# Attention with three single PSUM banks per pass, and a weight subtraction in four pieces

### Which function is being tuned?

```python
# layer 0 attention: ALiBi bias and causal mask
scores = jnp.einsum('bhqd,bhkd->bhqk', q, k) / jnp.sqrt(jnp.float32(HD))
scores = scores + bias
scores = jnp.where(causal, scores, jnp.finfo(scores.dtype).min)
attn = jax.nn.softmax(scores, axis=-1)
ctx = jnp.einsum('bhqk,bhkd->bhqd', attn, v)
...
# layer 1 attention: LoRA projections, no mask
scores = jnp.einsum('bhqd,bhkd->bhqk', q, k) * SCALE
attn = jax.nn.softmax(scores, axis=-1)
...
# both layers
x = x + 0.5 * ffn(_layernorm(x)); x = x + attn(_layernorm(x)); x = x + 0.5 * ffn(_layernorm(x))
```

### What does the change do?

- The first pass writes three single banks in turn (the two of pair_a and one of pair_b) instead of two; the second pass writes the other three banks of pair_b in turn, half by half, instead of two pairs. The exponential of a unit becomes two instructions of half the width, each with its own count.
- In layer 0 the first pass has no mask matmul any more. VectorE adds a mask tile from SBUF, negates and takes the minimum in one instruction with a second operand and an output tile. The second pass keeps its mask matmuls, behind all products of the slot.
- The statistics of the next layer normalisation move from slots 1 and 4 to slots 7 and 9 (ahead of adding the output product), its transposes from slots 6 and 14 to 13 and 15.
- In the expert stages the subtraction for one tile of weights becomes four instructions of a quarter of the columns; the last one counts.

The diff is cut to its core; the other places only replace the index modulo 2 by modulo RING, which is 3, and load the new mask tile.

```diff
...
 OUT_SLOTS = (7, 9)
-LN_SLOTS = (6, 14)
+LN_SLOTS = (13, 15)
...
                     pool.wait_ge(w_hi_made, n + 1)
-                    pool.tensor_tensor(w, raw[:, n % RING, 0:width(n)], hi.bitcast(F32),
-                                       ALU.subtract).then_inc(w_split, 1)
+                    step = width(n) // 4
+                    for at in range(0, width(n), step):
+                        c = slice(at, at + step)
+                        ins = pool.tensor_tensor(w[:, c], raw[:, n % RING, c], hi[:, c].bitcast(F32), ALU.subtract)
+                    ins.then_inc(w_split, 1)
...
         if causal:
-            mask_in = sb("mask_in", [P, 3, P], F32)
-            mask = sb("mask", [P, 3, P], BF16)
+            mask_in = sb("mask_in", [P, 2, P], F32)
+            mask = sb("mask", [P, 2, P], BF16)
+            ahead = sb("ahead", [P, S], F32)
+            masked = sb("masked", [P, RING, S], BF16)
...
-        banks = [sh.pair_a[:, 0], sh.pair_a[:, 1]]
-        ps_scores = sh.pair_b
+        banks = [sh.pair_a[:, 0], sh.pair_a[:, 1], sh.pair_b[0][:, 0]]
+        ps_scores = [sh.pair_b[0][:, 1], sh.pair_b[1][:, 0], sh.pair_b[1][:, 1]]
...
+        def score_unit(m, u, half):
+            return 2 * (B_UNITS * m + u) + 1 - half
...
-                    if unit >= 2:
-                        pe.wait_ge(a_taken, unit - 1)
-                    return banks[unit % 2]
+                    if unit >= RING:
+                        pe.wait_ge(a_taken, unit - RING + 1)
+                    return banks[unit % RING]
...
                     rows = slice(64 * half, 64 * half + K_MAX)
-                    return pe.matmul(out[:, 0:end], stack[0][rows, b % 2, 2 * g + pair, q * P:(q + 1) * P],
-                                     stack[1][rows, b % 2, 2 * g + pair, 0:end], start=True, stop=not causal)
...
-                def max_masked(unit, n):
-                    q = n // 2
-                    return pe.matmul(banks[unit % 2][:, q * P:k_end(q)], mask[:, 0], mask[:, 1], start=False, stop=True)
...
-                def scores_free(m, u):
...
-                    if u == 0:
+                    pe.matmul(out[:, 0:end], stack[0][rows, b % 2, 2 * g + pair, q * P:(q + 1) * P],
+                              stack[1][rows, b % 2, 2 * g + pair, 0:end], start=True, stop=True).then_inc(a_full, 1)
+                def scores(m, u, half):
+                    b, g, k, pair = m // G, m % G, u // 2, u % 2
+                    n = score_unit(m, u, half)
+                    if u == 0 and half == 1:
                         pe.wait_ge(max_stacked, 64 * (m + 1))
-                    if B_UNITS * m + u >= 2:
-                        pe.wait_ge(b_taken, B_UNITS * m + u - 1)
...
-                def scores(m, u, half):
...
-                    b, g, k, pair = m // G, m % G, u // 2, u % 2
+                    if n >= RING:
+                        pe.wait_ge(b_taken, n - RING + 1)
...
                     rows = slice(64 * half, 64 * half + K_ALL)
-                    return pe.matmul(ps_scores[u % 2][:, half, lo:S], stack[1][rows, b % 2, 2 * g + pair, k * P:(k + 1) * P],
-                                     stack[0][rows, b % 2, 2 * g + pair, lo:S], start=True, stop=not causal)
...
-                def scores_masked(u, half):
-                    lo = q_start(u // 2)
-                    return pe.matmul(ps_scores[u % 2][:, half, lo:lo + P], mask[:, 0], mask[:, 2], start=False, stop=True)
+                    ins = pe.matmul(ps_scores[n % RING][:, lo:S], stack[1][rows, b % 2, 2 * g + pair, k * P:(k + 1) * P],
+                                    stack[0][rows, b % 2, 2 * g + pair, lo:S], start=True, stop=not causal)
+                    if not causal:
+                        ins.then_inc(b_full, 1)
+                def scores_masked(m, u, half):
+                    n, lo = score_unit(m, u, half), q_start(u // 2)
+                    pe.matmul(ps_scores[n % RING][:, lo:lo + P], mask[:, 0], mask[:, 1], start=False,
+                              stop=True).then_inc(b_full, 1)
...
                     b, g = m // G, m % G
-                    pe.wait_ge(b_taken, B_UNITS * m + 2 * k + 2)
+                    pe.wait_ge(b_taken, score_unit(m, 2 * k + 1, 0) + 1)
...
                             unit += 1
-                        scores_free(m, u)
...
                             max_rows(m2, n)
-                            first = max_scores(unit, m2, n, 0)
+                            max_scores(unit, m2, n, 0)
                             scores(m, u, 1)
-                            both = scores(m, u, 0)
-                            second = max_scores(unit + 1, m2, n, 1)
-                            if causal:
-                                first = max_masked(unit, n)
-                                scores_masked(u, 1)
-                                both = scores_masked(u, 0)
-                                second = max_masked(unit + 1, n)
-                            first.then_inc(a_full, 1)
-                            both.then_inc(b_full, 1)
-                            second.then_inc(a_full, 1)
+                            scores(m, u, 0)
+                            max_scores(unit + 1, m2, n, 1)
                         else:
+                            scores(m, u, 1)
                             scores(m, u, 0)
-                            both = scores(m, u, 1)
-                            if causal:
-                                scores_masked(u, 0)
-                                both = scores_masked(u, 1)
-                            both.then_inc(b_full, 1)
+                        if causal:
+                            scores_masked(m, u, 1)
+                            scores_masked(m, u, 0)
...
                     lo = q_start(k)
-                    n = B_UNITS * m + u
-                    act.wait_ge(b_full, n + 1)
-                    if n >= PROBS:
-                        act.wait_ge(pv_made, (n - PROBS) // 2 + 1)
-                    act.activation(probs[:, u % PROBS, :, lo:S], ps_scores[u % 2][:, :, lo:S], ACT.Exp,
-                                   scale=float(HD) ** -0.5).then_inc(b_taken, 1)
+                    if B_UNITS * m + u >= PROBS:
+                        act.wait_ge(pv_made, (B_UNITS * m + u - PROBS) // 2 + 1)
+                    for half in (1, 0):
+                        n = score_unit(m, u, half)
+                        act.wait_ge(b_full, n + 1)
+                        act.activation(probs[:, u % PROBS, half, lo:S], ps_scores[n % RING][:, lo:S], ACT.Exp,
+                                       scale=float(HD) ** -0.5).then_inc(b_taken, 1)
...
                             invert_den(m - 1)
-                        if t == 3 and b < B - 1:
+                        if t == OUT_SLOTS[0] and b < B - 1:
...
                         dve.wait_ge(a_full, unit + half + 1)
-                        dve.tensor_reduce(neg_max[:, m % 2, q, j:j + 1], banks[(unit + half) % 2][:, 0:k_end(q)], AX.X,
-                                          ALU.max, negate=True).then_inc(a_taken, 1)
+                        end, out, got = k_end(q), neg_max[:, m % 2, q, j:j + 1], banks[(unit + half) % RING][:, 0:k_end(q)]
+                        if causal:
+                            dve.tensor_tensor_reduce(out=masked[:, (unit + half) % RING, 0:end], in0=got, in1=ahead[:, S - end:S], scale=-1.0,
+                                                     scalar=-NEG, op0=ALU.add, op1=ALU.min,
+                                                     accum_out=out).then_inc(a_taken, 1)
+                        else:
+                            dve.tensor_reduce(out, got, AX.X, ALU.max, negate=True).then_inc(a_taken, 1)
...
                             split_max(m + 1)
+                        if b < B - 1 and t == OUT_SLOTS[0]:
+                            ln.stats(dve, (b + 2) % B, b + 2)
+                        if b < B - 1 and t == OUT_SLOTS[1]:
+                            ln.normalise(dve, (b + 2) % B, b + 2)
...
                         if b < B - 1:
-                            if t == 1:
-                                ln.stats(dve, (b + 2) % B, b + 2)
-                            if t == 4:
-                                ln.normalise(dve, (b + 2) % B, b + 2)
...
     ahead = np.arange(P)[None, :] > np.arange(P)[:, None]
-    a["masks"] = np.stack([np.eye(P), NEG * ahead, NEG * ahead.T], 1)
+    a["masks"] = np.stack([np.eye(P), NEG * ahead.T], 1)
+    a["ahead"] = np.concatenate([np.zeros((P, S - P)), NEG * ahead], 1)
...
         sel[j, HD, j] = 1.0

...
```

More of the change, by code:

```diff
@@ L1099, in _ @@
                     sp.dma_start(alibi[:], dram["alibi"]).then_inc(mask_loaded, 16)
+                    sp.dma_start(ahead[:], dram["ahead"]).then_inc(mask_loaded, 16)
                 for dst, src in ((wo, dram["wo"][layer]), (bo, dram["bo"][layer]), (den_sel, dram["den_sel"])):
@@ L1217, in max_scores @@
                     rows = slice(64 * half, 64 * half + K_MAX)
```

(38 more changed lines are left out.)

### What did one profiled run look like?

How to read it: one execution, slowest core, us unless ns; L and a number is a source line. 1 busy time by engine, 2 the same in 40 slices (tenths; PEclk the granted TensorE clock), 3 DMA queues, 4 the chain that set the end, 5 groups by cost and what they waited for, 6 DMA issues and landing times. The chain is left out here.

```text
span 1942.1 us, 28002 instructions
## 1 busy us (share of the span) xinstructions
PE 1530.1 (79%) x8876; PEld 1139.5 (59%) x8876; DVE 1021.4 (53%) x2314; ACT 744.7 (38%) x1167; POOL 520.9 (27%) x474
## 2 busy tenths in 40 slices
PE   4589945888888875989569989458888887878996
PEld 4579933444444365988467988323343433767995
DVE  5664544443434256645565644466656563565553
ACT  2334421333333432444243444105545456433441
POOL 2531354111111044322354131330111110352133
PEclk9689975888889877999688999668888999878998
DMA  4234435404040032343232352253131400322453
GB/s 168 98 96 155 134 99 62 64 4 66 2 65 2 2 116 83 128 153 107 97 113 68 115 166 74 60 67 50 18 53 15 61 7 2 104 96 72 145 155 103
DMA packets 104200, 157.58 MB, mean 81 GB/s; under 512 B 17216, under 2 KB 77904, under 8 KB 104064
## 3 DMA queue, kind: packets, MB, share of 16 engines
q1 hardware_dynamic: 85184, 109.11, 19.8%
q0 software_dynamic: 18880, 46.69, 10.2%
HBM read 75.39 MB, written 54.53 MB: 67 GB/s over the span
## 5 line engine op out<-in xcount | busy, mean ns | idle before, releaser
L1502 DVE TENSOR_REDUCE a_neg_max<-pair_a 128x1 f32<-128x512 f32 (+3 forms) x512 | 279.2, 584 | 170.8 <-PE pair_a L1223 119.2
L1423 ACT ACTIVATE a_probs<-pair_b 128x1024 f32<-128x1024 f32 (+3 forms) x256 | 218.9, 859 | 282.7 <-PE pair_b L1242 160.5
L1218 PE MATMUL pair_a<-a_k_stack,a_q_stack 62*128 62x512 f32 (+3 forms) x512 | 227.8, 490 | 114.9 <-DVE a_neg_max L1502 69.8
L1218 PEld LDWEIGHTS pair_a<-a_k_stack,a_q_stack 62*128 62x128 f32 x512 | 99.7, 208 | 271.2 <-issue 119.4
L408 POOL DMA_INDIRECT f_arena<-sorted_y,f_y_idx x128 | 123.2, 963 | 357.9 <-issue 189.5
L1237 PE MATMUL pair_b<-a_q_stack,a_k_stack 64*128 64x512 f32 (+3 forms) x512 | 173.1, 442 | 6.0 <-DMA a_q_stack<-a_max_lo 4.2
L396 POOL DMA_INDIRECT sorted_x<-rows,f_idx x128 | 127.3, 995 | 180.3 <-DVE f_idx L768 144.9
L68 PE MATMUL pair_a<-f_ws_hi,f_hid_hi 128*128 128x256 f32 x288 | 90.9, 316 | 62.9 <-DVE x L835 27.8
L68 PE MATMUL pair_b<-f_wr_hi,f_xt_hi 128*128 x384 | 137.4, 358 | 0.0
L1255 PE MATMUL bank<-a_probs,a_v_one 128*32 128x512 f32 (+3 forms) x1024 | 135.5, 605 | 2.1 <-ACT a_heads L1430 1.5
L1159 POOL TENSOR_TENSOR a_context<-a_heads,a_rden 128x512 f32<-128x512 f32 x32 | 40.9, 1277 | 358.0 <-ACT a_rden L1437 358.0
(11 more groups left out here) (216 smaller groups left out, 3593.9 us busy)
## 6 DMA issues: line engine op xcount, KB each, us to landing
f_arena<-sorted_x SPq DMA_DIRECT2D x192, 128.0 KB, 2.2
sorted_y<-f_hid SPq DMA_DIRECT2D x96, 256.0 KB, 2.1
f_arena<-in_routed SPq DMA_DIRECT2D x32, 608.0 KB, 3.7
sorted_x<-zero SPq DMA_DIRECT2D x64, 128.0 KB, 1.7
a_q_stack<-a_qk_hi SPq DMA_DIRECT2D x64, 128.0 KB, 4.2
a_k_stack<-a_qk_hi POOLq DMA_DIRECT2D x64, 128.0 KB, 4.4
f_arena<-in_shared SPq DMA_DIRECT2D x18, 384.0 KB, 3.5
a_q_stack<-a_qk_lo SPq DMA_DIRECT2D x32, 128.0 KB, 5.1
```

Source lines behind the costliest of these rows:

```text
L1218: return pe.matmul(out[:, 0:end], stack[0][rows, b % 2, 2 * g + pair, q * P:(q + 1) * P], stack[1][rows, b % 2, 2 * g + pair, 0:end], star ...
L1423: act.activation(probs[:, u % PROBS, :, lo:S], ps_scores[u % 2][:, :, lo:S], ACT.Exp, scale=float(HD) ** -0.5).then_inc(b_taken, 1)
L1502: dve.tensor_reduce(neg_max[:, m % 2, q, j:j + 1], banks[(unit + half) % 2][:, 0:k_end(q)], AX.X, ALU.max, negate=True).then_inc(a_taken, 1)
```

### How long did it take before?

| What | Value |
|---|---|
| Median of 3 runs | 1951.23 us |
| The profiled execution's own time | 1944.0 us |
| Its span | 1942.1 us |
| Granted TensorE clock, mean | 0.859 |
| TensorE busy | 1530.1 us (79%) |
| VectorE busy | 1021.4 us (53%) |
| ScalarE busy | 744.7 us (38%) |
| GpSimd busy | 520.9 us (27%) |

### Did it help?

The kernel now needs 6.4% less time.

The changed kernel takes 1827.93 us (median of 4 runs, 1826.0 to 1829.2) against 1952.26 us (median of 4) for the kernel before on the same chip: a ratio of 0.9364, with a 95% interval of 0.9331 to 0.9397.

The account below looks back on a forecast made before the run. The prediction took the loop from matmul to VectorE's reduction and back to the bank to bound the attention stages. Its terms, 70 + 26 - 10 = 86 us saved, gave 1866 us, range 1810 to 1922.

Parts of the forecast that it names:

- the third bank and the moved layer normalisation: Attention stages: 60% of the 114.9 us TensorE idled before matmuls for the maximum would go, about 70 us.
- the mask matmuls: First pass of the causal attention stage: dropping 256 mask matmuls, 102 ns of weight load each, saves 26 us of TensorE.
- ScalarE's exponential by halves: Second attention pass: two 512-wide exponentials add 33 us over 256 units, mostly in idle time; 10 us charged.
- the other side: Causal attention: two-source reduction takes twice 584 ns, the third bank can't hide it, VectorE bounds, about 1985 us; slower 0.09.
- the loop from first-pass matmul to VectorE's reduction and back to the bank: Both attention stages: this loop, not one engine's work, sets the time; a third bank lets TensorE run one reduction further ahead.
- The two-source reduction: Causal attention on VectorE: 0.1 us allowed for each of 256, 26 us, inside its 170.8 us of waiting.
- The split subtraction: Expert stages on GpSimd: shorter pieces free VectorE sooner, but TensorE hardly waits there, so zero gain.

### Why was the prediction right, and short of the gain?

The forecast was 1866 us, between 1810 and 1922: 70 us less for the third bank and the moved layer normalisation, 26 us less for the mask matmuls, 10 us more for ScalarE's exponential by halves, 86 us in all. Measured were 1827.93 us, 124 us less. (From 1951.23 us, 86 us less are 1865 us and not 1866; and for the 1985 us that it gave for the other side no working stands there.)

**The main cause.** The third bank of the first pass brought nearly all of the gain. With the banks alone changed, the kernel took 0.9471 of the time before (5.3% less, about 100 us); the whole change took 0.9364 (6.4% less, 124 us); with only the first pass set back to two banks it took 0.9810. With the mask kept on TensorE in both, the third bank took the kernel from 0.9927 to 0.9404 of the time before, and layer 0's attention from 408.2 to 345.3 us, 62.9 of the 64.0 us that the stage gained.

**The mechanism held.** The prediction said that the loop from first-pass matmul to VectorE's reduction and back to the bank sets the attention stages, and that a bank more cuts it. The runs bear that out: with two banks, and the rest of the change kept, the weight loads of the first pass had 216.9 us of idle time ahead of them, 82.2 us of it until a reduction of layer 1 ended; with three banks they had 103.4 + 47.2 us, 26.5 + 13.8 us of it so ended. The row of the two-bank kernel (weight loads, whole run; at the end the idle time and what ended it), then those of the changed kernel:

```profile
L1230 PEld LDWEIGHTS pair_a<-a_k_stack,a_q_stack 62*128 62x128 f32 x512 | 100.7, 207 | 216.9 <-DVE a_neg_max L1505 82.2 <-issue 55.6 <-DVEq L1492 32.9
```

```profile
L1242 PEld LDWEIGHTS pair_b<-a_q_stack,a_k_stack 64*128 64x128 f32 x512 | 85.1, 198 | 63.1 <-ACT a_probs L1419 39.9 <-DMA a_q_stack<-a_max_lo 16.1 <-issue 6.0
...
L1229 PEld LDWEIGHTS pair_a<-a_k_stack,a_q_stack 62*128 62x128 f32 x334 | 64.9, 206 | 103.4 <-issue 46.3 <-DVE a_neg_max L1504 26.5 <-DVEq L1491 16.5
...
L1229 PEld LDWEIGHTS pair_b<-a_k_stack,a_q_stack 62*128 62x128 f32 x178 | 36.2, 203 | 47.2 <-issue 19.8 <-DVE a_neg_max L1504 13.8 <-DVEq L1491 5.2
```

In the kernel before, the weight loads of the two passes had these rows:

```profile
L1218 PEld LDWEIGHTS pair_a<-a_k_stack,a_q_stack 62*128 62x128 f32 x512 | 99.7, 208 | 271.2 <-issue 119.4 <-ACT a_probs L1423 51.0 <-DVE a_neg_max L1502 38.8
...
L1237 PEld LDWEIGHTS pair_b<-a_q_stack,a_k_stack 64*128 64x128 f32 x512 | 76.1, 203 | 17.2 <-ACT a_probs L1423 6.4 <-DMA a_q_stack<-a_max_lo 5.5 <-issue 4.8
```

So the wait did not all go: ahead of the second pass's loads it rose from 17.2 to 63.1 us, 39.9 us of it until an exponential ended. Part of it passed from VectorE to ScalarE. These rows show what was waited for, but not what it cost, since a load can stand idle while the matmul ahead of it still runs: in the two-bank kernel one load came after 0.60 us of idle time, and its matmul after 0.28 us.

**The terms that were too small: 70 us for the third bank and the layer normalisation, less 10 us for ScalarE.** With all of the change but the mask, the kernel took 1826.7 us where the kernel before took 1943.24 us on the same chip: 116.5 us less, for which the prediction had 60 us. Its 70 us were 60% of the 114.9 us for which TensorE stood idle ahead of the first-pass matmuls, and as idle time they came out about right. In one trace of each of these two kernels, TensorE's idle time in the two attention stages (length less busy time) fell from 170.8 to 98.3 us, by 72.5 us. What the prediction had no term for is TensorE's busy time: with the same number of matmuls it fell from 656.9 to 609.8 us in these stages, by 47.1 us. The granted clock rose from 0.83 to 0.88 in layer 0 and from 0.85 to 0.90 in layer 1; the ratio of the clocks alone would cut the busy time by 324.3 x (1 - 0.83 / 0.88) + 332.6 x (1 - 0.85 / 0.90) = 36.9 us, an estimate. Where the other 10 us come from isn't shown, since ends of matmuls in the trace are modelled. The Trainium skill ("TensorE: Matmul & The Clock Gate", "Part 1: The HAM clock gate") says that the throttled rate is the default and that activity releases it. These rows agree in direction: less idle time stands with the higher clock.

The third bank by itself, two against three with the mask on TensorE and the rest of the change in both, took 44.7 us of idle and 64.1 us of busy time from the two stages. With two banks the rest had taken 27.8 us of idle time and added 17.0 us of busy time. The layer normalisation's part is small: with it back in its old slots the kernel took 0.9444 of the time before, 0.8% more than the changed kernel.

**The term that was not there: 26 us for the mask matmuls.** With three banks and the mask put back on TensorE the kernel took 0.9404 (0.9381 to 0.9427) of the time before, with the mask on VectorE 0.9364 (0.9331 to 0.9397). That is 0.4%, about 8 us, which these runs can't tell from nothing, and in the traces layer 0's attention takes 345.3 us with the 256 matmuls and 346.5 us without. With them, TensorE was idle for 41.8 us of that stage and had a granted clock of 0.88, without them 47.0 us and 0.84. The rows of the 1472 matmuls that are not masks add up to 380.1 us with them and to 399.6 us without (they overlap, so the sums are more than the stage): the matmuls that stayed became longer. With two banks only, the move is worth 30.7 us in that stage: the mask's place matters while VectorE is what the next matmul waits for, and the bank had taken most of that wait away already.

**The costs.** ScalarE's exponential by halves was charged with 10 us, out of 33 us that two instructions of half the width would add; its rows grew by 15.5 us (218.9 to 234.4 us). With two banks and the mask on TensorE, so that this, the moved layer normalisation and the split subtraction remained, the kernel was 0.7% faster than before, where the layer normalisation was worth 0.8% with three banks: if it is worth the same with two, no cost is left in the time. A wait is to be seen, though: the second pass's weight loads had 34.7 us of idle time there, 18.5 us of it until an exponential ended, against 17.2 and 6.4 us before. The two-source reduction was allowed 0.1 us; the trace shows 687 + 82 ns against 687 ns for the plain one of 512 columns in the same stage, so 0.08 us. That is far from double, which was the way in which the time would have ended on the other side. The split subtraction was put at zero; with one instruction the kernel took 0.9386 (0.9354 to 0.9418), not to be told from 0.9364.

So the sum was right in direction and in its range, and its closeness owes something to luck: 60 us stood for what measured 116.5 us, and 26 us for a mask that, with the bank in place, was worth about 8 us by the runs, not to be told from nothing. Without the 26 us it would have said about 1892 us, still in its range, but 64 us from the measured time where it was 38.

### What carries over to other kernels?

Where an engine waits for a buffer to come free, try one more buffer first, even if another ring has to give one up: here a fourth score bank was worth less than a third bank for the maxima. Don't price it by idle time alone: here the same matmuls were also busy for 47.1 us less, at a higher granted clock. The Trainium skill ("Perfetto Trace Analysis", "Matmuls" under "Optimizing Tensor Performance") gives the rule to rotate independent matmul groups through banks. Here a rotation over two wasn't enough where one reduction takes 0.68 us. Two remedies for one wait don't add: price each with the other in place. And work taken from TensorE is worth its time only if TensorE doesn't idle, or slow down, in its stead.

### What did the runs show of the hardware that had not been expected?

Fewer matmuls can mean a lower granted clock for those that stay. In layer 0's causal attention, with three banks for the first pass, the clock was 0.88 in both traces with the first pass's mask on TensorE (345.3 and 352.2 us) and 0.84 in all three traces without it (346.5, 348.6 and 345.8 us). With the masks, a stage of 1984 matmuls had 41.8 us idle; without, one of 1728 had 47.0 us. The granted clock has two levels, 1.2 and 2.4 GHz, and these are means over the stage, so without the masks TensorE spent more of it at the lower one. With two banks the clock was 0.83 with the masks and 0.82 without.

A reduction with a second operand and an accumulator stands in the trace as two instructions on VectorE, 687 ns and 82 ns for 512 columns. The 256 read-outs add up to 20.9 us, yet VectorE's busy time in the stage rose by only 1.1 us over that of the plain reduction (170.3 against 169.2 us): they overlap in the records with what stands beside them.
